# Squares moved from GpSimd to ScalarE, in place of the relu, in the last feed-forward of a four-part network

## The chip, the cores and the metric

The kernel runs on all 8 cores of one Trainium2 chip. Each core computes the first layer for the whole batch and the second layer for its own 4 of the 32 batches (1,024 of 8,192 tokens); the cores send each other nothing. The metric is the device time of the slowest core, in microseconds (us).

## The reference, cut to what matters

```
x = layernorm(x + scan_mixer(x))            # first layer: all 32 batches
x = layernorm(x + relu_squared_ffn(x))
x = layernorm(x + attention(x))             # second layer: own batches from here
x = layernorm(x + experts(x))

experts(x):                                 # 1,024 own tokens of width 128
  combine = router(x)                       # 32 experts, 6 chosen of 4 groups, weights by sigmoid
  h = square(relu(x @ up_w.T))              # 32 experts x 64 hidden units
  h = h * combine                           # one weight for an expert and a token
  out = h @ down_w                          # summed over the experts
  shared = square(relu(x @ shared_up.T)) @ shared_down.T   # 256 hidden units, no weight
  return out + shared
```

The change lies in the last part, `experts`, in `square(relu(..))`.

## The kernel before

All of the change is in `second_layer`, in its last stage. The hidden units (32 x 64 routed and 256 shared) are cut into `NB` = 18 slices of 128 units, 16 of them routed (`NRB`) and 2 shared; the tokens into 2 chunks of 512. That makes `NB2` = 36 blocks of 128 hidden units by 512 tokens, numbered `g` = 0 to 35 in the order of `BLOCKS`: blocks 0 and 1 are the shared slices of the first chunk, 2 to 17 its routed slices, 18 to 33 the routed slices of the second chunk, 34 and 35 its shared ones.

A block goes through these steps:

- **up(g)**, TensorE (lines 1085, 1086, 1148): three matmuls of 512 columns into one of three PSUM banks `U`. The bank must have been read by the relu of block g-3.
- **relu**, ScalarE (line 1251): from the bank into `r`, a ring of `NR` = 5 tiles that the profile calls relu.
- **square**: from `r` into `h2`, a ring of `NH` = 27 tiles that the profile calls relu_sq. `square_on_act` gives it to ScalarE (line 1257) for 13 of the 36 blocks, to GpSimd (line 1307) for 23.
- **weigh(g)**, VectorE (line 1426), routed blocks only: `h2` times the expert's weights, into a ring of 5 tiles `h` (the profile shows them by the names of dead tensors whose space they take: up_raw, squares, x_own_tok). For blocks 2 to 13 the weights come from PSUM, where **spread(g)** (TensorE, line 1164) has put them; its bank must have been released by weigh(g-2). For blocks 14 to 33 they come from SBUF (weights_wide), loaded by ten transfers from a copy of the weights in DRAM (combine_rows).
- **down(g)**, TensorE (line 1169): the product with the down weights, added up in one bank for each chunk.

Every engine walks the same list of steps, written out by hand: steps -24 to 38 on TensorE, ScalarE and GpSimd, 0 to 38 on VectorE. In steps -24 to 0 there is one up in each step, afterwards one in every second step until block 35 has been made in step 21 (`ups`). So 26 ups stand ahead of everything else; while TensorE makes them, VectorE computes the router (line 869 and those behind it, `Router.choose`). In step `SB` = 2 TensorE makes down(0) and down(1), transposes the combine weights (`R.turn`, line 918), and waits for their copy by ScalarE (`R.copy`, line 923, tile combine_ch), from which it makes the rows for DRAM (`gather`, line 1156) and the spreads. ScalarE copies the two sets of rows out in steps 2 and 4 (line 1266); SyncE sends them to DRAM (line 1061) and then issues the ten loads (line 1068), which queue behind both row transfers. weigh(g) stands in step g, down(g) in step g+3, so VectorE may run ahead of TensorE by as much as the ring `h` allows. In step 37 ScalarE normalises the first chunk (line 1274); the last two blocks go through `down_last` (line 1181), and the output of the second chunk follows.

`squared(eng, g)` is the wait for the square of block g: on one semaphore for ScalarE's squares, on another for GpSimd's. `square_free(eng, g)` is the wait for a free tile of `h2`; it is empty for blocks 0 to 26.

Of the kernel before, what the change touches and what calls it, by code (L numbers as in the profile page):

```python
# [9 lines left out]
ALU = mybir.AluOpType  # L10
ACT = mybir.ActivationFunctionType
AX = mybir.AxisListType

P = 128
# [5 lines left out]
CH = 512  # L20
# [13 lines left out]
NB = NRB + SHARED // P  # L34
# [891 lines left out]
def second_layer(nc, t, m, bank, out):  # L926
# [4 lines left out]
    with ExitStack() as ctx:  # L931
        sb = lambda n, s, d=F32: ctx.enter_context(nc.sbuf_tensor(n, s, d))
        sem = lambda n: ctx.enter_context(nc.semaphore(n))
# [9 lines left out]
        U, C, O, TK = [VP[0], VP[1], KP[0]], [KP[1], ST], QP, [GW, GW, GW, VP[1]]  # L943
# [17 lines left out]
        NB2, NR = OCH * NB, 5  # L961
        LEAD, LAG = 24, 3
        TURN = 4
        NH = LEAD + 3
        flat = lambda ap: ap.rearrange("p a b -> p (a b)")
        r = [sb(f"relu{k}", [P, CH]) for k in range(NR)]
        h = [flat(m["up_raw"][:, 3 * TT:4 * TT, :])] + [flat(m["sq"][:, a:a + TT, :]) for a in (SQ["Wd"], SQ["Wq"])] + [
            flat(m["tok"][:, :, :])[:, c * CH:(c + 1) * CH] for c in range(OCH)]
        h2 = [sb(f"relu_sq{k}", [P, CH]) for k in range(NH)]
# [22 lines left out]
        s_ss = [sem(f"square_sums3_{c}") for c in range(OCH)]  # L992
        s_ve, s_rstd, x3_turned, s_x3, s_xh, s_xl, lg_mm = (sem(n) for n in (
            "var3_done", "rstd3_done", "x3_turned", "x3_copied", "x3_hi_done", "x3_lo_done", "logits_mm"))
        u_mm, c_mm, s_r, s_h2, s_h2a, s_h, d_mm, s_o, o_turned = (sem(n) for n in (
            "up_mm", "weight_mm", "relu_done", "square_done", "square_act_done", "hid_done", "down_mm", "out_copied",
            "out_turned"))
        s_parts4, s_mv4, s_ve4, s_rstd4, d_half, s_rest, s_nmr4 = (sem(n) for n in (
            "parts4_done", "mv4_done", "var4_done", "rstd4_done", "down_half", "rest_done", "minus_mean_rstd4"))
# [16 lines left out]
        routed_before = lambda g: sum(1 for i in range(g) if routed(i))  # L1016

        TAPER, SLOW, LEAST = 2, 2, 3

        square_on_act = lambda g: g % 3 == 1 if g < LEAD else g % 5 in (0, 2)  # L1020
        count = lambda f, g: sum(1 for i in range(g) if f(i))

        def order(lead):

            return range(-lead, NB2 + LAG)

        def ups(g):

            ahead = lambda s: s + LEAD - min(LEAD - LEAST, max(0, s - TAPER + SLOW) // SLOW)
            return range(max(0, ahead(g - 1) + 1), min(ahead(g) + 1, NB2))  # L1030


        def squared(eng, g):

            if square_on_act(g):
                eng.wait_ge(s_h2a, count(square_on_act, g + 1))
            else:
                eng.wait_ge(s_h2, g + 1 - count(square_on_act, g + 1))

        def hidden(eng, g):  # L1040

# [6 lines left out]
        def square_free(eng, g):  # L1048

            if g >= NH and routed(g - NH):  # L1050
                eng.wait_ge(s_h, routed_before(g - NH) + 1)
            elif g >= NH:
                eng.wait_ge(d_mm, g - NH + 1)
# [161 lines left out]
        @block.scalar  # L1215
        def _(e):
            def weights_high(j):
                e.activation(cut("up_hi", j), cut("up_raw", j), ACT.Copy).then_inc(w_hi, 1)

            for j in range(HI_EARLY):  # L1220
                weights_high(j)
            e.wait_ge(dv, DV_END)
            for n, (c, bank, dst, done, b) in enumerate(((0, VP, v, s_v, 2), (1, VP, v, s_v, 2), (0, QP, q, s_q, 0),
                                                         (0, KP, k_, s_k, 1), (1, QP, q, s_q, 0), (1, KP, k_, s_k, 1))):
                need(e, raw_mm, n - OCH + 1)
                e.activation(dst[c][:, :], bank[c][:, :], ACT.Sigmoid, bias=aux[:, 3 + b:4 + b], scale=aux[:, b:b + 1]).then_inc(done, 1)
            for j in range(HI_EARLY, NW):
                weights_high(j)
            for c in range(OCH):
                e.wait_ge(m_mm, c + 1)  # L1230
                e.activation(mp[c][:, :, :], bq(MP[c][:, 0:BC * P]), ACT.Copy).then_inc(s_mp, 1)
            for k in range(TT):
                e.wait_ge(s_zz, k // HT + 1)
                e.activation(junk[0][:, k, :], z[0][:, k, :], ACT.Square, accum_out=ss[0][:, k:k + 1]).then_inc(s_ss[0], 1)
            for k in range(TT):
                e.wait_ge(s_rstd, k // HT + 1)
                e.activation(x3k[0][:, k, :], z[0][:, k, :], ACT.Copy, scale=rstd[0][:, k:k + 1]).then_inc(normed3[0], 1)
            for c in range(OCH):
                e.wait_ge(x3_turned, c + 1)
                e.activation(x3T[c][:, :], X3[c][:, :], ACT.Copy).then_inc(s_x3, 1)  # L1240
                e.activation(xh[c][:, :], X3[c][:, :], ACT.Copy).then_inc(s_xh, 1)
            for c in range(OCH):
                e.wait_ge(lg_mm, c + 1)
                e.activation(R.S[:, c * TT:(c + 1) * TT, :], LG[c][:, 0:TT * NE].rearrange("p (k c) -> p k c", k=TT),
                             ACT.Sigmoid).then_inc(R.s_S, 1)

            def relu(g):
                e.wait_ge(u_mm, g + 1)
                if g >= NR:
                    squared(e, g - NR)  # L1250
                e.activation(r[g % NR][:, :], U[g % 3][:, :], ACT.Relu).then_inc(s_r, 1)  # L1251

            def square(g):
                if square_on_act(g):
                    e.wait_ge(s_r, g + 1)
                    square_free(e, g)
                    e.activation(h2[g % NH][:, :], r[g % NR][:, :], ACT.Square).then_inc(s_h2a, 1)

            for g in order(LEAD):
                if g == SB:  # L1260
                    for c in range(OCH):
                        R.copy(e, CT, c)
                if g in (SB, SB + 2):
                    c = int(g > SB)
                    e.wait_ge(rows_mm, c + 1)
                    e.activation(cr[c][:, :], O[1][0:NE, :], ACT.Copy).then_inc(rows_out, 1)
                for b in ups(g):
                    relu(b)
                for b in ups(g - 1):
                    square(b)  # L1270
                if g - LAG == NB + TURN + 12:
                    for k in range(TT):
                        e.wait_ge(s_nmr4, k // HT + 1)
                        e.activation(x4[0][:, k, :], TK[0][:, k * P:(k + 1) * P], ACT.Identity, bias=nmr4[:, k:k + 1],
                                     scale=rstd4[0][:, k:k + 1]).then_inc(normed4[0], 1)

        @block.gpsimd
        def _(e):
            def weights_low(j):
                e.wait_ge(w_hi, j + 1)  # L1280
                e.tensor_tensor(cut("up_lo", j), cut("up_raw", j), cut("up_hi", j).bitcast(F32), ALU.subtract).then_inc(w_lo, 1)

            e.memset(power[:, :], -0.5).then_inc(power_set, 1)
            for j in range(LO_EARLY):
                weights_low(j)
            e.wait_ge(power_set, 1)
            e.wait_ge(dv, 8)
            e.tensor_tensor(st[:, 5, :], st[:, 4, :], power[:, 0:3], ALU.pow).then_inc(pw, 1)  # L1288
            e.wait_ge(dv, DV_END)
            for j in range(LO_EARLY, HI_EARLY):  # L1290
                weights_low(j)
            for c in range(OCH):
                own = m["tok"][:, c * TT:(c + 1) * TT, 0:D]
                e.tensor_tensor(own, own, m["bp_cen"][:, :].rearrange("p (a c) -> p a c", a=1).broadcast_to([P, TT, D]),
                                ALU.add).then_inc(own_ready, 1)
            for j in range(HI_EARLY, NW):
                weights_low(j)
            for n in range(NHALF):
                c, _, ts = half(n)
                e.wait_ge(s_ve, n + 1)  # L1300
                e.tensor_tensor(rstd[c][:, ts], ve[c][:, ts], power[:, 0:HT], ALU.pow).then_inc(s_rstd, 1)

            def square(g):
                if not square_on_act(g):
                    e.wait_ge(s_r, g + 1)
                    square_free(e, g)
                    e.tensor_tensor(h2[g % NH][:, :], r[g % NR][:, :], r[g % NR][:, :], ALU.mult).then_inc(s_h2, 1)  # L1307

            def root(n):
                c, _, ts = half(n)  # L1310
                e.wait_ge(s_ve4, n + 1)
                e.tensor_tensor(rstd4[c][:, ts], ve4[c][:, ts], power[:, 0:HT], ALU.pow).then_inc(s_rstd4, 1)

            for g in order(LEAD):
                for b in ups(g):
                    square(b)
                if g - LAG == NB + TURN + 4:
                    root(0)
                    root(1)
            root(NHALF - 2)  # L1320
            root(NHALF - 1)

# [203 lines left out]
```

## Time and profile before

| | |
|---|---|
| time, median of 3 runs | 212.97 us (212.28 to 213.46) |
| the profiled execution's own time | 211.27 us |
| its span on the slowest core (core 3) | 209.5 us |
| spans of the 8 cores | 208.2 to 209.5 us |
| mean granted TensorE clock of the 8 cores | 0.992 to 0.998 |
| busy share of TensorE, VectorE, ScalarE, GpSimd | 93%, 77%, 69%, 55% |

The span runs from the first to the last instruction of the profiled core; what the execution's time has beyond it lies before and after. Busy shares are means over the whole span. The second layer's part that the change touches lies in the last third of the span.

### The profile page before, as it was taken

How to read it: one execution, taken by the hardware profiler on the slowest of the kernel's cores; microseconds unless marked ns; L12 is line 12 of the kernel's file. 1: busy time of each engine (PE TensorE's matmuls, PEld its weight loads, DVE VectorE, ACT ScalarE, POOL GpSimd, SP SyncE). 2: the span in 40 equal slices, each digit the busy share in tenths (PEclk: the TensorE clock that was granted, in tenths of full speed). 3: DMA queues.
4: the chain of work that ended last, by engine and by line, in shares of the span. 5: the costliest groups of instructions: out<-in, count | busy, mean ns of one | idle time of the engine just before them, and what ended most of it. 6: DMA issues, size and time to landing. Idle time of an engine off the chain costs nothing. (4 is left out here: it accounts for less than half of the span.)

```text
span 209.5 us, 3985 instructions; the slowest of 8 cores (208.2 to 209.5 us)
## 1 busy us (share of the span) xinstructions
PE 195.4 (93%) x1195; PEld 145.2 (69%) x1195; DVE 162.2 (77%) x455; ACT 144.0 (69%) x431; POOL 115.8 (55%) x149
## 2 busy tenths in 40 slices
PE   7789999998999999999999988999999999999980
PEld 6536767876889988999988855778786454554450
DVE  1079769899998999999889955757996645798844
ACT  3157899877979998999986678678997723330200
POOL 7072234789745596876675438836998131231202
PEclk9999999999999999999999999999999999999998
DMA  4999963430140003200000000000000199998101
GB/s 70 282 301 303 268 249 78 84 64 3 39 104 13 2 0 87 68 3 0 0 2 3 2 0 0 5 2 0 0 0 3 25 175 217 215 217 180 40 14 50
DMA packets 9620, 16.58 MB, mean 79 GB/s; under 512 B 1786, under 2 KB 5854, under 8 KB 8958
## 3 DMA queue, kind: packets, MB, share of 16 engines
q1 hardware_dynamic: 9088, 15.80, 29.9%
q0 software_dynamic: 112, 0.39, 1.2%
q8 instruction: 10, 0.16, 0.3%
q10 hardware_dynamic: 398, 0.12, 0.3%
q14 instruction: 12, 0.10, 0.2%
HBM read 13.69 MB, written 0.66 MB: 68 GB/s over the span
## 5 line engine op out<-in xcount | busy, mean ns | idle before, releaser
L1307 POOL TENSOR_TENSOR relu_sq<-relu 128x512 f32<-128x512 f32 x23 | 24.6, 1089 | 23.6 <-ACT relu L1251 23.5
L1251 ACT ACTIVATE relu<-bank 128x512 f32<-128x512 f32 x36 | 20.6, 597 | 15.3 <-PE bank L1148 15.0
L521 ACT ACTIVATE x_tok<-bank,rstd 128x128 f32<-128x128 f32 x64 | 18.2, 366 | 3.2 <-issue 2.7
L134 POOL TENSOR_TENSOR norm_rstd<-norm_var_eps,norm_power 128x4 f32<-128x4 f32 x16 | 19.2, 1200 | 2.0
L777 POOL TENSOR_SCALAR var_eps<-square_sum 128x4 f32<-128x4 f32 x16 | 3.9, 244 | 29.7 <-ACT square_unused L513 29.7
L384 PE MATMUL bank<-squares,k_sq 128*128 128x128 f32 x128 | 17.9, 283 | 1.4 <-DVE k_sq L671 1.2
L786 POOL TENSOR_TENSOR diff<-x_ch_sb 128x512 f32<-128x512 f32 x16 | 18.3, 1141 | 1.2 <-ACT x_ch_sb L527 1.2
L149 ACT ACTIVATE x_tok<-z,norm_rstd 128x128 f32<-128x128 f32 x54 | 17.3, 402 | 1.9 <-POOL norm_rstd L134 1.9
L780 POOL TENSOR_TENSOR rstd<-var_eps,power 128x4 f32<-128x4 f32 x16 | 17.5, 1092 | 1.3
L404 PEld LDWEIGHTS bank<-x_tok 128*128 128x128 f32 x112 | 14.5, 191 | 5.3 <-issue 5.3
L1085 PE MATMUL bank<-x_hi,up_hi 128*128 128x512 f32 x36 | 17.8, 495 | 0.0
L513 ACT ACTIVATE square_unused<-bank 128x128 bf16<-128x128 f32 x64 | 17.1, 303 | 0.8 <-PE bank L346 0.6
L384 PEld LDWEIGHTS bank<-squares,k_sq 128*128 128x128 f32 x128 | 15.5, 191 | 2.8 <-DVE k_sq L671 2.5
L317 PE MATMUL bank<-wd_centered,x_ch 128*128 128x128 f32 x128 | 17.3, 278 | 0.0
L375 PEld LDWEIGHTS bank<-squares,xr 128*128 128x128 f32 x128 | 15.9, 192 | 1.9 <-issue 1.6
L375 PE MATMUL bank<-squares,xr 128*128 128x128 f32 x128 | 16.9, 275 | 0.0
L317 PEld LDWEIGHTS bank<-wd_centered,x_ch 128*128 128x128 f32 x128 | 15.6, 192 | 1.6 <-issue 0.8
L369 PE MATMUL bank<-xk,squares 128*128 128x512 f32 x32 | 16.4, 595 | 0.0
L513 ACT ACTIVATION_READ_ACCUMULATOR square_unused<-bank 128x1 f32 x64 | 15.1, 236 | 0.0
L663 DVE SCALAR_TENSOR_TENSOR xk<-diff,channel_columns,x_ch_sb 128x512 f32<-128x512 f32 x16 | 11.9, 745 | 3.8 <-POOL diff L786 3.5
L404 PE MATMUL bank<-x_tok 128*128 128x129 f32 x112 | 14.8, 276 | 0.0
L1148 PE MATMUL bank<-x_lo,up_hi 128*128 128x512 f32 x36 | 14.3, 397 | 0.0
(227 smaller groups left out, 500.5 us busy)
## 6 DMA issues: line engine op xcount, KB each, us to landing
weights_wide<-combine_rows SPq DMA_DIRECT2D x10, 512.0 KB, 14.4
x_ch<-in_xT SPq DMA_DIRECT2D x3, 1024.0 KB, 12.7
h_stacked<-h_hi SPq DMA_DIRECT2D x24, 64.0 KB, 2.0
up_raw<-in_up SPq DMA_DIRECT2D x1, 1152.0 KB, 18.2
dn<-in_dn SPq DMA_DIRECT2D x1, 1152.0 KB, 20.0
x_ch<-in_xT SPq DMA_DIRECT2D x2, 512.0 KB, 8.3
h_stacked<-h_lo SPq DMA_DIRECT2D x12, 64.0 KB, 2.0
out<-up_raw SPq DMA_DIRECT2D x4, 128.0 KB, 1.9
```

Source lines behind the costliest of these rows:

```text
L134: pool.tensor_tensor(self.rstd[par][:, :], self.ve[par][:, :], self.power[:, :], ALU.pow).then_inc(self.rstd_done, 1)
L317: last = e.matmul(Y[p][:, k * P:(k + 1) * P], xT[:, c * CH + k * P:c * CH + (k + 1) * P], wd[:, :], start=(k == 0), stop=False, skip_group ...
L375: last = e.matmul(RP[:, k * P:(k + 1) * P], xr[p][:, k * P:(k + 1) * P], sq("W_r"), start=True, stop=True)
L384: last = e.matmul(VP[:, k * P:(k + 1) * P], k2[p][:, k * P:(k + 1) * P], sq("W_v"), start=True, stop=True)
L404: last = e.matmul(GP[:, 0:D + 1], normed(c)[:, k, 0:D], normed(c)[:, k, :], start=(c == 0 and k == 0), stop=(c == NCH - 1 and k == TT - 1) ...
L513: e.activation(junk[:, k, :], Y[p][:, k * P:(k + 1) * P], ACT.Square, accum_out=ss[p][:, k:k + 1]).then_inc(s_ss, 1)
L521: e.activation(x1k[c % 3][:, k, :], Y[p][:, k * P:(k + 1) * P], ACT.Copy, scale=rstd1[p][:, k:k + 1]).then_inc(normed1, 1)
L780: e.tensor_tensor(rstd1[p][:, :], ve1[p][:, :], power[:, :], ALU.pow).then_inc(s_rstd1, 1)
L786: e.tensor_tensor(bv(diff[p][:, :]), x1T[p][:, :, 1:T + 1], x1T[p][:, :, 0:T], ALU.subtract).then_inc(s_diff, 1)
L1085: e.matmul(U[g % 3][:, :], m["up_hi"][:, j, :], xh[c][:, :], start=True, stop=False, skip_group_check=True)
L1251: e.activation(r[g % NR][:, :], U[g % 3][:, :], ACT.Relu).then_inc(s_r, 1)
L1307: e.tensor_tensor(h2[g % NH][:, :], r[g % NR][:, :], r[g % NR][:, :], ALU.mult).then_inc(s_h2, 1)
```

## The change

ScalarE writes each relu straight into the `h2` tile of its block, and squares that tile in place later; GpSimd makes no squares, and the ring `r`, the second semaphore and `square_on_act` go. The wait for a free `h2` tile moves from the square to the relu. When ScalarE squares is given by a new table, `squares(g)`: two squares in the steps before 0 (at `SHARED_AT` = -14 and -7, for the shared blocks 0 and 1), and from step 0 on the square of block g+2 in step g (with block 2 in step 0). The order of TensorE's and VectorE's instructions stays.

```diff
-        r = [sb(f"relu{k}", [P, CH]) for k in range(NR)]
...
-        square_on_act = lambda g: g % 3 == 1 if g < LEAD else g % 5 in (0, 2)
-        count = lambda f, g: sum(1 for i in range(g) if f(i))
+        SHARED_AT = (-14, -7)
+
+        def squares(g):
+
+            def through(s):
+                return sum(s >= at for at in SHARED_AT) if s < 0 else s + LEAST
+            return range(max(0, through(g - 1)), min(through(g), NB2))
...
         def squared(eng, g):
 
-            if square_on_act(g):
-                eng.wait_ge(s_h2a, count(square_on_act, g + 1))
-            else:
-                eng.wait_ge(s_h2, g + 1 - count(square_on_act, g + 1))
+            eng.wait_ge(s_h2, g + 1)
...
             def relu(g):
                 e.wait_ge(u_mm, g + 1)
-                if g >= NR:
-                    squared(e, g - NR)
-                e.activation(r[g % NR][:, :], U[g % 3][:, :], ACT.Relu).then_inc(s_r, 1)
+                square_free(e, g)
+                e.activation(h2[g % NH][:, :], U[g % 3][:, :], ACT.Relu).then_inc(s_r, 1)
 
             def square(g):
-                if square_on_act(g):
-                    e.wait_ge(s_r, g + 1)
-                    square_free(e, g)
-                    e.activation(h2[g % NH][:, :], r[g % NR][:, :], ACT.Square).then_inc(s_h2a, 1)
+                e.wait_ge(s_r, g + 1)
+                e.activation(h2[g % NH][:, :], h2[g % NH][:, :], ACT.Square).then_inc(s_h2, 1)
...
-                for b in ups(g - 1):
+                for b in squares(g):
                     square(b)
...
-            def square(g):
-                if not square_on_act(g):
-                    e.wait_ge(s_r, g + 1)
-                    square_free(e, g)
-                    e.tensor_tensor(h2[g % NH][:, :], r[g % NR][:, :], r[g % NR][:, :], ALU.mult).then_inc(s_h2, 1)
-
...
-            for g in order(LEAD):
-                for b in ups(g):
-                    square(b)
-                if g - LAG == NB + TURN + 4:
-                    root(0)
-                    root(1)
+            root(0)
+            root(1)
             root(NHALF - 2)
             root(NHALF - 1)
```

ScalarE, from the last ups of the lead to step 5, in the kernel before (relu is line 1251, square line 1257; line 923 copies the combine weights, line 1266 the rows for DRAM):

```order
L1251 ACTIVATE relu<-bank 128x512 x3
L1257 ACTIVATE relu_sq<-relu 128x512
L1251 ACTIVATE relu<-bank 128x512 x2
L923 ACTIVATE combine_ch<-bank 96x512 x2
L1266 ACTIVATE up_raw<-bank 32x512
L1257 ACTIVATE relu_sq<-relu 128x512
L1251 ACTIVATE relu<-bank 128x512
L1266 ACTIVATE up_raw<-bank 32x512
L1251 ACTIVATE relu<-bank 128x512
L1257 ACTIVATE relu_sq<-relu 128x512
```

The same place on ScalarE in the changed kernel (relu is line 1250, square line 1254, the rows line 1263):

```order
L1250 ACTIVATE relu_sq<-bank 128x512 x7
L1254 ACTIVATE relu_sq<-relu_sq 128x512
L1250 ACTIVATE relu_sq<-bank 128x512
L1254 ACTIVATE relu_sq<-relu_sq 128x512
L923 ACTIVATE combine_ch<-bank 96x512 x2
L1263 ACTIVATE up_raw<-bank 32x512
L1254 ACTIVATE relu_sq<-relu_sq 128x512
L1250 ACTIVATE relu_sq<-bank 128x512
L1254 ACTIVATE relu_sq<-relu_sq 128x512
L1263 ACTIVATE up_raw<-bank 32x512
L1254 ACTIVATE relu_sq<-relu_sq 128x512
L1250 ACTIVATE relu_sq<-bank 128x512
```

In the lead the squares (one behind every third relu) have gone but for two; between the last two relus and the copy of the combine weights stand the squares of blocks 2 and 3, and ahead of the second copy of rows the squares of blocks 4 and 5, then one square in each step.

ScalarE's end of the stage before, from the relus of blocks 28 to 30 on (line 1274 normalises the first chunk):

```order
L1251 ACTIVATE relu<-bank 128x512 x3
L1257 ACTIVATE relu_sq<-relu 128x512
L1251 ACTIVATE relu<-bank 128x512 x2
L1257 ACTIVATE relu_sq<-relu 128x512
L1251 ACTIVATE relu<-bank 128x512 x3
L1257 ACTIVATE relu_sq<-relu 128x512
L1274 ACTIVATE up_raw<-bank,norm_minus_mean_rstd,norm_rstd 128x128 x4
```

And in the changed kernel, from the relu of block 33 on (the normalising is line 1271):

```order
L1250 ACTIVATE relu_sq<-bank 128x512
L1254 ACTIVATE relu_sq<-relu_sq 128x512 x2
L1250 ACTIVATE relu_sq<-bank 128x512
L1254 ACTIVATE relu_sq<-relu_sq 128x512 x2
L1250 ACTIVATE relu_sq<-bank 128x512
L1254 ACTIVATE relu_sq<-relu_sq 128x512 x13
L1271 ACTIVATE up_raw<-bank,norm_minus_mean_rstd,norm_rstd 128x128 x4
```

Two squares now stand behind each relu, and 13 (blocks 23 to 35) behind the last one, ahead of the normalising.

## Rows read from the trace of the kernel before

**Rows 1.** TensorE's waits by releaser, 140 to 210 us: total, times, longest.
```profile
PE bank L1156 <- ACT combine_ch L923: 0.7, 1, 0.7
PE bank L1191 <- DVE x_own_ch L1437: 0.3, 1, 0.3
```

**Rows 2.** Stretch, us, busy of PE, PEld, DVE, ACT, POOL; clock, DMA share, GB/s.
```profile
141.87:159.84 17.97, 17.97 (x79) 14.51 (x79) 16.64 (x67) 17.49 (x34) 16.43 (x16) 1.00 0.00 0
...
163.43:177.44 14.01, 14.01 (x48) 7.16 (x47) 7.59 (x11) 5.75 (x11) 3.12 (x3) 1.00 0.69 147
177.44:187.09 9.65, 9.65 (x30) 5.29 (x29) 7.94 (x10) 2.83 (x5) 3.12 (x3) 1.00 1.05 216
187.09:201.26 14.17, 14.17 (x37) 6.47 (x37) 9.97 (x26) 2.73 (x6) 2.21 (x2) 1.00 0.50 108
```

**Rows 3.** The chain that ended last, merged: start, us, engine, output, line.
```profile
159.60 0.23 PE bank L1148
159.84 1.72 PE bank L1169 x4
161.55 0.46 PE bank L918 x8
162.03 0.60 ACT combine_ch L923
...
166.81 0.22 PE bank L1164
...
176.74 0.23 PE bank L1086
...
191.82 9.44 PE bank L1169 x22
```

**Rows 4.** Groups from 140 to 210 us: busy, mean ns | idle before, releaser.
```profile
L1307 POOL TENSOR_TENSOR relu_sq<-relu 128x512 f32<-128x512 f32 x23 | 24.6, 1089 | 23.6 <-ACT relu L1251 23.5
L1251 ACT ACTIVATE relu<-bank 128x512 f32<-128x512 f32 x36 | 20.6, 597 | 15.3 <-PE bank L1148 15.0
L1257 ACT ACTIVATE relu_sq<-relu 128x512 f32<-128x512 f32 x13 | 8.1, 625 | 0.1
```

**Rows 5.** Timeline of TensorE and its weight loads: start, us, [idle before <-releaser].
```profile
160.96 0.12 PEld L918 LDWEIGHTS bank<-identity_bf,combine_parts 128*96 128x96 bf16 x1 [0.24 <-DVE combine_parts L913]
...
163.73 0.39 PE L1148 MATMUL bank<-x_lo,up_hi 128*128 128x512 f32 x1
```

**Rows 6.** Timeline of ScalarE, lead and steps 0 to 5.
```profile
159.49 1.08 ACT L1251 ACTIVATE relu<-bank 128x512 f32<-128x512 f32 x2
...
162.03 1.08 ACT L923 ACTIVATE combine_ch<-bank 96x512 bf16<-96x512 bf16 x2 [1.47 <-PE bank L918]
...
164.75 0.59 ACT L1266 ACTIVATE up_raw<-bank 32x512 f32<-32x512 f32 x1
```

**Rows 7.** Timeline of VectorE: two router operations, then weighs.
```profile
143.40 0.94 DVE L876 TENSOR_TENSOR sum_across<-pair_max 128x64 f32<-128x64 f32 x1
144.27 0.21 DVE L877 TENSOR_TENSOR sum_within<-pair_sum 128x64 f32<-128x64 f32 x1
...
164.39 1.37 DVE L1426 TENSOR_TENSOR squares<-bank,relu_sq 128x512 f32<-128x512 f32 x2 [0.23 <-PE bank L1164]
165.99 0.69 DVE L1426 TENSOR_TENSOR x_own_tok<-bank,relu_sq 128x512 f32<-128x512 f32 x1 [0.23 <-PE bank L1164]
167.07 0.69 DVE L1426 TENSOR_TENSOR x_own_tok<-bank,relu_sq 128x512 f32<-128x512 f32 x1 [0.39 <-PE bank L1164]
...
195.51 0.68 DVE L1426 TENSOR_TENSOR x_own_tok<-weights_wide,relu_sq 128x512 f32<-128x512 f32 x1
```

**Rows 8.** Busy time just after the loads' traffic ended, columns as in rows 2.
```profile
193.00:194.00 1.00, 1.00 (x4) 0.52 (x3) 0.97 (x4) 0.00 (x0) 1.00 (x1) 1.00 0.08 18
```

**Rows 9.** Timeline of ScalarE at the end of the stage.
```profile
187.13 0.60 ACT L1251 ACTIVATE relu<-bank 128x512 f32<-128x512 f32 x1 [1.81 <-PE bank L1148]
...
196.30 1.51 ACT L1274 ACTIVATE up_raw<-bank,norm_minus_mean_rstd,norm_rstd 128x128 f32<-128x128 f32 x4 [7.92 <-DVE norm_minus_mean_rstd L1454]
```

More of the change, by code:

```diff
@@ L994, in second_layer @@
             "var3_done", "rstd3_done", "x3_turned", "x3_copied", "x3_hi_done", "x3_lo_done", "logits_mm"))
-        u_mm, c_mm, s_r, s_h2, s_h2a, s_h, d_mm, s_o, o_turned = (sem(n) for n in (
-            "up_mm", "weight_mm", "relu_done", "square_done", "square_act_done", "hid_done", "down_mm", "out_copied",
+        u_mm, c_mm, s_r, s_h2, s_h, d_mm, s_o, o_turned = (sem(n) for n in (
+            "up_mm", "weight_mm", "relu_done", "square_done", "hid_done", "down_mm", "out_copied",
             "out_turned"))
```

## The prediction

> **What bounds the kernel now.** The change touches only the last stage of the second layer, so I read the trace from 140 us on. First who makes TensorE wait there: in 70 us there are two waits, 0.7 us for ScalarE's copy of the combine weights and 0.3 us at the very end [rows 1]. Then the busy time by stretch: TensorE is busy for the whole of the lead (141.87 to 159.84), of the steps with spreads (163.43 to 177.44), of the last steps with ups (to 187.09) and of the downs alone (to 201.26), at a granted clock of 1.00 [rows 2]. Then the chain that ended last: from the last up through two downs (1.72 us) and the transposes (0.46 us) to ScalarE's copy (0.60 us), then TensorE without a break until 201.26 [rows 3]. So TensorE's own work sets the time, and the other engines have a say in four ways only: the copy of the combine weights, a weigh that comes too late for a spread or a down, a relu that is late to free its bank, and the chain behind the last down.
>
> **What goes.** GpSimd loses 23 squares of 1,089 ns, 24.6 us of busy time [rows 4]. They lie beside TensorE's work, which hides them wholly: no wait of TensorE ended with a weigh or a relu [rows 1], so their removal is worth 0 on the path. If that cover were gone, one late square would cost TensorE at most its 1.1 us.
>
> **What comes.** ScalarE gets 23 more squares. No row shows a square made in place; the nearest are ScalarE's square of the same shape from the ring, 625 ns, the relu with 597 ns as the lower end, and GpSimd's 1,089 ns as the upper [rows 4]. I take 0.63 us, since engine, function and shape are the same, and add durations end to end, although neighbours overlap a little (two relus take 1.08 us, not 1.19 [rows 6]); that errs on the late side.
>
> In the lead ScalarE loses six of its eight squares; it was busy for 17.49 of 17.97 us [rows 2], and falls by some 3.8 us. TensorE waited for no relu there, so nothing is gained. From step 3 on a pair of steps asks of ScalarE one relu and two squares, 0.60 + 2 x 0.63 = 1.86 us. TensorE gives it more: six ups (blocks 26 to 31) in the 14.01 us and four (32 to 35) in the 9.65 us [rows 2], which is 2.3 and 2.4 us for each pair.
>
> **The copy of the combine weights** is the one place where ScalarE stands on the path, and the change puts two squares ahead of it. The last up ends at 159.84 (its third matmul starts at 159.60 [rows 3]) and an up takes 17.97 / 26 = 0.69 us [rows 2], so relu(24) can start at 159.15. With square(2), relu(25) and square(3) behind it ScalarE is through at 159.15 + 2 x 0.60 + 2 x 0.63 = 161.61. TensorE's transposes end at 161.55 + 0.46 = 162.01 [rows 3], and the copy started at 162.03, after 1.47 us of idling [rows 6]. 0.4 us are left; cost 0. At 1,089 ns a square it would be 0.5 us late, and TensorE with it.
>
> **Weighs in steps 2 to 6.** Now squares are made just ahead of their weighs. ScalarE is through with its copies at 162.03 + 1.08 + 0.59 = 163.70 [rows 6]; then square(4) to 164.33, relu(26) to 164.93 (its up ended at 163.96, 0.23 us after 163.73 [rows 5]), square(5) to 165.56, the second copy of rows to 166.15, square(6) to 166.78. The weighs of blocks 4, 5 and 6 started at 165.07 (the second of two that end at 165.76), 165.99 and 167.07 [rows 7]: margins of 0.7, 0.4 and 0.3 us. Behind VectorE there is more: weigh(4) holds up spread(6), at 166.81 in the chain [rows 3], only if it starts later than 0.69 us before, 166.12; so square(4) may be 1.8 us late. Cost 0.
>
> **The loads of the weights.** The second copy of rows ends at 166.15 in place of 164.75 + 0.59 = 165.34 [rows 6]. Its transfer and, queued behind it on SyncE, all ten loads start 0.8 us later. Before, their traffic was over by 193.0 (a DMA share of 0.08 in the next microsecond [rows 8]), and the first weigh of the last group, block 30, started at 195.51 [rows 7]. 2.5 us are spare. Then the eleven downs from 191.82 take 9.44 us [rows 3], so down(30) starts at 191.82 + 7 x 0.86 = 197.83, another 1.6 us behind that weigh's end. Cost 0.
>
> **The end.** The last relu ends at 187.73; 13 squares of 0.63 us take until 195.9, and the normalising of the first chunk, queued behind them, started at 196.30 [rows 9], when its input came. Cost 0. The relu's new wait for a free tile asks for down(0) in block 27 and the like, long done; the last roots on GpSimd keep their place.
>
> **VectorE and GpSimd.** The router's sum over 128x64 took 0.94 us at 143.40, while GpSimd squared, and its like 0.21 us at 144.27 [rows 7]. So VectorE will be through with the router some microseconds sooner. TensorE has no use for that: its transposes stand behind 26 ups and two downs, and the first starts in the chain where the last down ends [rows 3]. If the 0.24 us noted at its weight load [rows 5] were a wait for the router, that would be the whole gain. The Trainium skill, page "SBUF — State Buffer", section "Who interferes with whom", says that a VectorE instruction with two SBUF inputs contends with a GpSimd instruction that reads SBUF, and that the loser blocks. The two rows agree; by that rule weighs from SBUF get shorter too, and the sum stays the same, since no weigh is waited for.
>
> **The sum.** 0 for each part: the span stays at 209.5 us and the execution at 211.27, 1.77 us around it. That execution lay 0.8% below the median of the runs shown, 212.97; to that median I add 0 and get 213.0 us.
>
> **The rivals.**
>
> *ScalarE becomes the bound (slower).* If a square in place takes longer, because it reads what the same engine has just written, ScalarE's queue from 163.70 on decides: one copy, 10 relus and 32 squares (blocks 4 to 35) have to be done when TensorE reaches the last two blocks at 201.26. (201.26 - 163.70 - 0.59 - 6.0) / 32 = 0.97 us is the point. At 1,089 ns it is 32 x 0.12 = 3.8 us late, with the 0.5 us at the copy 4.3, so 217.3 us. For it: ScalarE's relus and squares grow from 20.6 + 8.1 = 28.7 us [rows 4] to some 43, and no row shows the operation. Against it: 625 ns leave a third of that time unused, and most squares read a tile written steps earlier. Chance 0.07. [...]
>
> *GpSimd's traffic had slowed TensorE (faster).* A matmul of an up takes 0.23 us in the chain, that of a spread, with as many columns, 0.22 [rows 3]. If the difference came from the traffic of 23 squares and fell away, 108 matmuls would save 0.01 us each, 1.1 us: 211.9 us. Against it: the pitch is 0.23 in the lead, where GpSimd is busy for 16.43 of 17.97 us, and 0.23 at 176.74, in a stretch where it is busy for 3.12 of 14.01 [rows 2, 3]. Chance 0.05.
>
> *The router had held TensorE up (a little faster).* At most the 0.24 us above: 212.7 us, not told from no change. Chance 0.04.
>
> **How the numbers follow.** No change 0.84, the rivals 0.07, 0.05 and 0.04. A measurement of this kernel tells about 0.5% from no change, 1.06 us. Faster: 0.05 for the second rival and 0.04 for runs that scatter (the profiled execution is 0.8% below the median), 0.09. Slower: 0.07. Same: 0.84. The range goes from 211.4, near the profiled execution's own time, to 214.0, 0.5% above the median; the faster rival at 211.9 lies inside it, the slower one at 217.3 outside, with 0.07, and some scatter.
>
> **What the profile would show.** Right: TensorE's waits from 140 us on stay at 0.7 and 0.3 us; squares in place at about 0.63 us; ScalarE idle ahead of the copy of the combine weights; the loads over by about 194; router operations near 0.21 us where they were near 0.94; VectorE idle for some microseconds more ahead of the first weigh. Wrong: a wait of TensorE for a weigh or a relu, a copy of the combine weights later than the transposes, squares above 0.97 us, or another pitch of the ups.

## The result, and the profile after

The changed kernel took 215.07 us (median of 9 runs, 212.56 to 243.72), the kernel before 212.28 us on the same chip (9 runs, 211.00 to 213.46). The ratio is 1.0092, 95% interval [1.0054, 1.0129]: slower, by some 2.0 us. Executions that ran disturbed, as 243.72 us with one die at a lower clock, are left out of all ratios here, and of the medians and ranges of spans and of the time outside them. The two medians above differ by 2.8 us, the means of the runs that are kept by 1.9.

The profiled execution took 215.40 us. Spans of the cores, with the mean granted TensorE clock:

```profile
core 3: 208.3 us, clock 0.991
core 4: 209.3 us, clock 0.996
core 5: 212.3 us, clock 0.987
...
core 7: 208.4 us, clock 0.998
```

Seven cores lie where they lay before (208.2 to 209.5). Core 5 is 3 us longer, and even so 215.40 - 212.3 = 3.1 us lie outside the longest span, against 1.77 before. These two are the places to look at, for the stage that was changed has not got longer. Here are TensorE's waits from 140 us on, on core 5 (total, times, longest), which answer [rows 1]:

```profile
PE bank L1156 <- ACT combine_ch L923: 0.7, 1, 0.7
PE bank L1191 <- DVE x_own_ch L1424: 0.3, 1, 0.3
```

The same two waits to a tenth of a microsecond, and no new one. The lead and the steps with spreads, on core 5 (columns as in [rows 2]; core 5 runs 2.83 us later than the core of [rows 3], by the start of the two downs before the transposes, 162.67 against 159.84):

```profile
144.70:162.60 17.90, 17.90 (x79) 14.54 (x79) 9.77 (x68) 15.85 (x29) 0.00 (x0) 1.00 0.00 1
166.20:180.20 14.00, 14.00 (x48) 7.13 (x47) 7.60 (x11) 9.43 (x19) 0.00 (x0) 1.00 0.57 137
```

TensorE is as busy as before; ScalarE falls in the lead from 17.49 to 15.85 us, and rises in the steps from 5.75 to 9.43. The page's groups of GpSimd's roots, of the relu and of the square in place (busy us, mean ns | idle before, releaser), which answer [rows 4]:

```profile
L1303 POOL TENSOR_TENSOR norm_rstd<-norm_ve,power 128x2 f32<-128x2 f32 x4 | 3.6, 902 | 64.1 <-DVE norm_ve L1435 64.1
L1250 ACT ACTIVATE relu_sq<-bank 128x512 f32<-128x512 f32 x36 | 21.3, 598 | 9.7 <-PE bank L1148 7.9
L1254 ACT ACTIVATE relu_sq<-relu_sq 128x512 f32<-128x512 f32 x36 | 20.4, 620 | 0.0
```

ScalarE's own timeline at the copy of the combine weights and at the end of the squares (start, us, [idle before <-releaser]):

```profile
163.49 0.63 ACT L1254 ACTIVATE relu_sq<-relu_sq 128x512 f32<-128x512 f32 x1
164.87 1.08 ACT L923 ACTIVATE combine_ch<-bank 96x512 bf16<-96x512 bf16 x2 [0.74 <-PE bank L918]
...
190.48 6.87 ACT L1254 ACTIVATE relu_sq<-relu_sq 128x512 f32<-128x512 f32 x13
199.16 1.51 ACT L1271 ACTIVATE up_raw<-bank,norm_minus_mean_rstd,norm_rstd 128x128 f32<-128x128 f32 x4 [1.82 <-DVE norm_minus_mean_rstd L1441]
```

And VectorE's first router sum over 128x64, which answers [rows 7]:

```profile
146.25 0.23 DVE L876 TENSOR_TENSOR sum_across<-pair_max 128x64 f32<-128x64 f32 x1
```

**Core 5's 3 us** arose in the first layer, in code that the change doesn't touch. Its first input came late: TensorE waited 2.78 us for x_ch, core 4's 0.79 us. TensorE's timeline on core 5 and on core 4, in this order:

```profile
9.80 1.07 PE L303 MATMUL bank<-x_ch,w_delta_b 128*32 128x256 f32 x16 [2.78 <-DMA x_ch<-in_xT]
8.23 1.07 PE L303 MATMUL bank<-x_ch,w_delta_b 128*32 128x256 f32 x16 [0.79 <-DMA x_ch<-in_xT]
```

From 19 to 23 us core 5's granted clock was then 0.57, the mean of a stretch in which it fell to the lower of its two levels (1.2 GHz), and core 4's 1.00 (the stretch on core 5, then on core 4):

```profile
19.00:23.00 4.00, 4.00 (x33) 2.08 (x36) 3.21 (x7) 1.76 (x11) 1.77 (x2) 0.57 0.72 201
19.00:23.00 4.00, 3.79 (x49) 2.65 (x41) 3.26 (x7) 3.50 (x11) 1.77 (x2) 1.00 0.64 188
```

Such a core occurs with the kernel before too: in 17 of the 21 executions of it that are kept in the second job the slowest core had a mean clock below 0.99. I take it for a draw: the slowest span of the changed kernel has a median of 212.0 us in this job and of 210.6 in the second (c_after below).

**The time outside the span** is the second place. A window may lie behind the last instruction, and then shows what the DMA engines still moved. First the kernel before on core 3, whose last instruction ended at 209.5, then the changed kernel on core 5, 212.3: the first microsecond behind the end, the second, and 1.4 us more (the last three columns are clock, DMA share and GB/s).

```profile
209.50:210.50 1.00, 0.00 (x0) 0.00 (x0) 0.00 (x0) 0.00 (x0) 0.00 (x0) 0.50 0.02 8
210.50:211.50 1.00, 0.00 (x0) 0.00 (x0) 0.00 (x0) 0.00 (x0) 0.00 (x0) 0.50 0.00 0
211.50:212.90 1.40, 0.00 (x0) 0.00 (x0) 0.00 (x0) 0.00 (x0) 0.00 (x0) 0.99 0.00 0
```

```profile
212.30:213.30 1.00, 0.00 (x0) 0.00 (x0) 0.00 (x0) 0.00 (x0) 0.00 (x0) 0.50 0.02 8
213.30:214.30 1.00, 0.00 (x0) 0.00 (x0) 0.00 (x0) 0.00 (x0) 0.00 (x0) 0.50 0.03 8
214.30:215.70 1.40, 0.00 (x0) 0.00 (x0) 0.00 (x0) 0.00 (x0) 0.00 (x0) 0.52 0.05 12
```

Before, 8 KB are moved behind the end (8 GB/s for 1 us) and then nothing; the records of that core stop 2.03 us behind its last instruction. After, another 8 KB follow, and then 16 KB (12 GB/s for 1.4 us, about 17 KB). The trace's DMA records give these transfers their queues: the 8 KB are instruction loads of queue q14, the 16 KB one of queue q8, the two instruction queues of the page. On core 5 the second q14 load starts 1.81 us behind the last instruction and takes 0.53 us; the q8 load starts at 2.23, takes 1.09 us and ends at 3.32, which is where that core's records stop. In both profiled executions the records of the slowest core stop 0.24 us beyond the execution's own time. The same holds for the profiled executions of all fourteen runs in this document: on the core whose records stop last, they stop 0.24 or 0.25 us beyond the time. So **here the execution ends when this load has ended**. In c_after and v_ring the core that ends last is not the one with the longest span, so the time outside the longest span measures the late load only roughly. That queue q8 is TensorE's is an inference, shown by the experiments with TensorE's program below.

All 8 cores of the changed kernel have the second q14 load behind the end, cores 1, 5 and 7 the q8 load too; no core of the kernel before has either. Inside the span the page counts one load less on each of the two queues; on core 5 the late q8 load is the tenth. Kernel before, then after:

```profile
q8 instruction: 10, 0.16, 0.3%
q14 instruction: 12, 0.10, 0.2%
```

```profile
q8 instruction: 9, 0.15, 0.3%
q14 instruction: 11, 0.09, 0.1%
```

### The profile page after: what moved, and what is told of

It reads as the page before. It is cut to its first block and busy times, and to the rows that moved or that the text cites. A ratio compares the mean times of both kernels' runs of the same rounds, so it can differ in the third digit from the quotient of the medians.

```text
span 212.3 us, 3954 instructions; the slowest of 8 cores (208.3 to 212.3 us)
## 1 busy us (share of the span) xinstructions
PE 196.6 (93%) x1195; PEld 145.6 (69%) x1195; DVE 152.6 (72%) x455; ACT 156.8 (74%) x454; POOL 91.2 (43%) x126
## 5 line engine op out<-in xcount | busy, mean ns | idle before, releaser
L1303 POOL TENSOR_TENSOR norm_rstd<-norm_ve,power 128x2 f32<-128x2 f32 x4 | 3.6, 902 | 64.1 <-DVE norm_ve L1435 64.1
L1250 ACT ACTIVATE relu_sq<-bank 128x512 f32<-128x512 f32 x36 | 21.3, 598 | 9.7 <-PE bank L1148 7.9
L1254 ACT ACTIVATE relu_sq<-relu_sq 128x512 f32<-128x512 f32 x36 | 20.4, 620 | 0.0
L384 PEld LDWEIGHTS bank<-squares,k_sq 128*128 128x128 f32 x128 | 15.5, 191 | 2.8 <-DVE k_sq L671 2.5
```

Of the source, the lines that this page charges most:

```text
L384: last = e.matmul(VP[:, k * P:(k + 1) * P], k2[p][:, k * P:(k + 1) * P], sq("W_v"), start=True, stop=True)
L1250: e.activation(h2[g % NH][:, :], U[g % 3][:, :], ACT.Relu).then_inc(s_r, 1)
L1254: e.activation(h2[g % NH][:, :], h2[g % NH][:, :], ACT.Square).then_inc(s_h2, 1)
```

## The experiments

Each was run in five rounds beside the kernel before. The table has the ratio to it with its interval; medians of the slowest core's span and of the execution's time less that span ("outside", with its smallest and largest); and, in the profiled execution, the cores of 8 with a q8 load behind the last instruction. The kernel before had 1.74 to 1.92 us outside in each of the 88 runs of it that are kept in the four jobs.

| kernel | ratio | slowest span | outside | q8 load late |
|---|---|---|---|---|
| changed, first job | 1.0092 [1.0054, 1.0129] | 212.0 | 3.07 (2.16 to 3.33) | 3 |
| c_before | 0.9975 [0.9923, 1.0027] | 210.1 | 1.80 (1.74 to 1.84) | 0 |
| c_after | 1.0030 [0.9977, 1.0082] | 210.6 | 2.90 (2.10 to 3.38) | 4 |
| v_ring | 1.0043 [0.9995, 1.0090] | 211.3 | 2.96 (2.00 to 3.28) | 4 |
| v_unused | 0.9983 [0.9951, 1.0016] | 210.8 | 1.81 (1.76 to 1.92) | 0 |
| p16 | 1.0038 [0.9998, 1.0079] | 210.9 | 1.83 (1.74 to 2.92) | 0 |
| p4 | 1.0076 [1.0040, 1.0112] | 210.8 | 3.27 (2.55 to 3.79) | 3 |
| t16 | 1.0072 [1.0040, 1.0104] | 211.5 | 2.88 (1.94 to 3.23) | 1 |
| p28 | 1.0107 [1.0061, 1.0153] | 212.5 | 1.92 (1.78 to 2.16) | 5 |
| pe16 | 1.0041 [1.0007, 1.0075] | 211.0 | 2.03 (1.77 to 2.11) | 0 |
| pe48 | 1.0017 [0.9979, 1.0055] | 210.8 | 2.05 (1.89 to 2.14) | 0 |
| b_pe48 | 1.0039 [1.0006, 1.0073] | 211.5 | 1.79 (1.75 to 1.87) | 0 |
| p16_pe48 | 1.0031 [1.0000, 1.0061] | 211.5 | 1.80 (1.76 to 1.94) | 0 |

**c_before and c_after.** The two kernels once more, without an edit.

> The kernel before itself, in the place of a candidate. Theory A (the time was lost at the kernel's start, where nothing was changed: one core's first loads came late and its TensorE clock fell for some 3 us; how often that happens is chance or the place in the series): ratio 1.000 within 0.006 if it is chance, near 1.009 if it is the place in the series. Theory B (the change itself, through memory layout, program length or GpSimd's absence, makes such starts more frequent): ratio 1.000 within 0.004. Rival C (the last stage got slower): 1.000.

> The changed kernel once more. Theory A by chance: ratio below 1.005 this time, with as many cores at a mean clock of 0.987 as the kernel before has. Theory B: 1.009 again, most runs with one or more cores at 0.987 and a span of 210.5 to 212 us. Rival C: 1.009, with spans of all eight cores longer than 209.5 us.

The slowest spans now agree (the kernel before had 210.8 in that job), while the time outside again differs by 1.1 us. So part of the first job's 2.0 us was not repeated, which fits a draw of slow cores, and 1.1 us is repeated. In c_after's trace 7 of the 8 cores have a second q14 load behind the end. The ratio alone, with an interval of half a per cent each way, would not have told this; the time outside the span does, since it scatters by 0.1 us in the kernel before.

**v_ring.** The ring of relu tiles is still allocated, and used by nothing:

```
         h2 = [sb(f"relu_sq{k}", [P, CH]) for k in range(NH)]
+        r = [sb(f"relu{k}", [P, CH]) for k in range(NR)]
```

> The changed kernel with the relu ring's five tiles still set aside, unused, so that every tile of the last stage has its old place in memory. If the layout is what makes bad starts more frequent (theory B, layout): ratio 1.000 within 0.004. Theory B by program length or by GpSimd's idleness: 1.009. Theory A: as the changed kernel.

2.96 us outside, as in the changed kernel: where the tiles lie in SBUF isn't the cause.

**v_unused.** GpSimd makes 23 products of 128x512 again, at the old places in its order, and nobody reads them. The ring is set aside again to hold them, and a memset fills the one tile that they read; the change is otherwise whole. The edit, cut to GpSimd's part:

```
+            e.memset(r[0][:, :], 1.0).then_inc(s_unused, 1)
+            n_unused = 1
+            for g in order(LEAD):
+                for b in ups(g):
+                    if not (b % 3 == 1 if b < LEAD else b % 5 in (0, 2)):
+                        e.wait_ge(s_r, b + 1)
+                        e.wait_ge(s_unused, max(1, n_unused - 2))
+                        e.tensor_tensor(r[1 + n_unused % 4][:, :], r[0][:, :], r[0][:, :], ALU.mult).then_inc(s_unused, 1)
+                        n_unused += 1
...
```

> The changed kernel with the ring set aside and GpSimd making 23 products of 128x512 that nobody uses, at the places of its old squares: program length, layout and GpSimd's traffic as before, only ScalarE's part of the change is left. Theory B by program length or by GpSimd's traffic: ratio 1.000 within 0.004. If ScalarE's part alone does it: 1.009. Theory A: as the changed kernel.

1.81 us outside and a ratio of 0.9983: the extra time is gone although ScalarE makes all 36 squares. So the move to ScalarE by itself shows no cost; what costs is that something is missing on GpSimd. Behind the last instruction of core 3, at 211.3, the picture is that of the kernel before:

```profile
211.30:212.30 1.00, 0.00 (x0) 0.00 (x0) 0.00 (x0) 0.00 (x0) 0.00 (x0) 0.50 0.03 8
212.30:213.30 1.00, 0.00 (x0) 0.00 (x0) 0.00 (x0) 0.00 (x0) 0.00 (x0) 0.50 0.00 0
```

**p16, p4 and t16** ask whether it is GpSimd's work or its instructions: memsets of one column, 16 (p16) or 4 (p4) ahead of the first root, or 16 behind the second (t16). They write to a tile `fill` that nobody reads. The edit of p16, without that tile:

```
+            for i in range(16):
+                e.memset(fill[:, i:i + 1], 0.0)
             root(0)
             root(1)
```

> The changed kernel with 16 memsets of one column on GpSimd, ahead of its first root, on a tile nobody reads; they run in some 2 us around 140 us, and GpSimd idles for 52 us behind them as in the changed kernel. Theory D (the extra time lies outside the span: GpSimd's shorter program reaches the load of its last piece of instructions only at the kernel's end, some 1.2 us): time beyond the slowest span 1.8 us in place of 2.9, 12 transfers on the instruction queue q14 in place of 11, ratio 1.000 within 0.005. Rival E (GpSimd's long idleness costs the time at the end): 2.9 us beyond the span, 1.003 to 1.009.

> The same with 4 memsets. Theory D: either as the changed kernel (2.9 us beyond the span, 11 transfers) or as before (1.8 us, 12 transfers), and the two go together; nothing between. Rival E: 2.9 us whatever the number of transfers.

> The changed kernel with the 16 memsets behind GpSimd's second root, at about 195 us, so that its long wait is the same and its program as long as with the memsets in front. Theory D: the load of instructions comes at 195 us, still inside the span; 1.8 us beyond the span, 12 transfers, ratio 1.000 within 0.005. Rival E: 2.9 us beyond the span. If a load needs GpSimd idle and the span ends too soon: between.

p16 does no work worth the name, and GpSimd idles as long as in the changed kernel, yet 6 of the 10 runs that are kept have 1.74 to 1.83 us outside, and the page again counts 12 q14 loads in the span. The other four have 2.56 to 2.92, where theory D had said 1.8; the trace is of one of the six, so it does not show what came late in the four. p4 has 11 and 2.55 us or more outside in all 12 runs. That speaks for the loads and against the idleness, but does not settle it: t16, with 12 loads in the span, has 2.88 us, where D had said 1.8 and E 2.9. Its late piece is another one: core 1, whose last instruction ended at 211.5, has no second 8 KB, and still the 16 KB of q8.

```profile
211.50:212.50 1.00, 0.00 (x0) 0.00 (x0) 0.00 (x0) 0.00 (x0) 0.00 (x0) 0.50 0.03 8
212.50:213.50 1.00, 0.00 (x0) 0.00 (x0) 0.00 (x0) 0.00 (x0) 0.00 (x0) 0.50 0.00 0
213.50:214.90 1.40, 0.00 (x0) 0.00 (x0) 0.00 (x0) 0.00 (x0) 0.00 (x0) 0.60 0.04 12
```

So two loads have to be told apart: the q14 load, which I take for GpSimd's, since 16 memsets there bring it into the span, and the q8 load.

**p28, pe16, pe48 and b_pe48.** p28 has 28 memsets at the place of p16's. pe16 and pe48 leave GpSimd as the change has it, and give TensorE 16 or 48 small matmuls behind its last transpose, where it has nothing else to do; b_pe48 does that to the kernel before. The edit of pe48:

```
             turn(NHALF - 2)
             turn(NHALF - 1)
+            for i in range(48):
+                e.matmul(C[0][0:8, 0:8], m["identb"][:, 0:8], m["identb"][:, 0:8], start=True, stop=True,
+                         skip_group_check=True)
```

> The changed kernel with 28 one-column memsets on GpSimd ahead of its third-norm-to-fourth-norm wait, which gives GpSimd as many instructions as before (229). Theory F (closing load): after the last profiled instruction each engine clears its semaphores by instructions that must be loaded; in the changed kernel the piece that holds GpSimd's falls behind the last instruction (1.84 us, 0.4 us long), the closing part of every core grows from 2.03 to 2.30 us, and on some cores a 16 KB load of TensorE's, begun 2.23 us behind the last instruction, falls inside it and has to end: 3.1 to 3.3 us. With GpSimd's length restored: closing part 2.03 us on all eight cores, no TensorE load behind the end, 1.75 to 1.85 us outside the slowest span in all runs, ratio 0.997 to 1.003. Theory E (GpSimd idle for 50 us before the end is what costs): 2.5 to 3.3 us outside as in the changed kernel, ratio 1.005 to 1.009.

> The changed kernel with 16 matmuls of 8 x 8 on TensorE behind its last transpose (32 instructions, where it has nothing else to do for 5 us). Theory F: GpSimd's late piece stays, so the closing part stays at 2.30 us or more; TensorE's 16 KB load comes 32 instructions earlier by its own count, and if that takes it out of the closing part the time outside the slowest span falls from 2.9 to 2.06 us, else it stays at 2.9 to 3.3. Theory E (GpSimd's idleness alone): 2.9 us, unchanged. Theory H (TensorE's own load alone makes all of the extra): 1.8 us once it is out of the way.

> The same with 48 such matmuls (96 instructions). Theory F: 2.06 us outside the slowest span if TensorE's load has left the closing part, with GpSimd's late piece still there; E: 2.9 us; H: 1.8 us. Span unchanged (208 to 212 us), as the matmuls end before the last stores do.

> The kernel before with the 48 small matmuls at TensorE's end. Theory F: 1.75 to 1.85 us outside the slowest span and ratio 0.997 to 1.003, unless the move itself brings TensorE's load into the 2.03 us of the closing part, which would show as 2.5 to 3.3 us and as a 16 KB load behind the last instruction. Theory E: 1.8 us, since GpSimd works as before. Theory H: anything, by where the load then falls.

pe16 and pe48 decide it. The q8 load started at 202.1 to 205.0 us on each of their 16 cores, none behind the end, and the time outside fell from 2.9 to 2.03 and 2.05 us. Theory F had said 2.06, E 2.9 and H 1.8. The changed kernel was not run beside them in that job: the 2.9 us are c_after's, from the second job. The 48 matmuls cost the span nothing, since they end at 205.38, 4 us ahead of the core's last instruction. Here they are on core 6 of pe48, and then the windows behind its end at 209.6:

```profile
203.67 0.44 PE L1191 MATMUL bank<-squares,x_own_ch 128*128 128x128 f32 x2 [0.30 <-DVE x_own_ch L1427]
204.04 1.34 PE L1215 MATMUL bank<-identity_bf 128*8 128x8 bf16 x48
```

```profile
209.60:210.60 1.00, 0.00 (x0) 0.00 (x0) 0.00 (x0) 0.00 (x0) 0.00 (x0) 0.50 0.02 8
210.60:211.60 1.00, 0.00 (x0) 0.00 (x0) 0.00 (x0) 0.00 (x0) 0.00 (x0) 0.50 0.03 8
211.60:213.00 1.40, 0.00 (x0) 0.00 (x0) 0.00 (x0) 0.00 (x0) 0.00 (x0) 0.89 0.00 0
```

The second 8 KB is still there, the 16 KB are gone. Of the 1.1 us, then, about 0.85 is the q8 load (2.9 to 2.05) and about 0.25 the late q14 load (2.05 to 1.79). Since instructions added on TensorE move the q8 load, q8 is its queue: all 32 cores of the four kernels that have them (pe16, pe48, b_pe48, p16_pe48) have ten q8 loads inside the span, while every other kernel has cores with nine. b_pe48 stays at 1.79 us, as F said; its ratio of 1.0039 lies above F's 1.003 and comes from the spans.

p28 went against F's account of how the two hang together. Its q14 loads are in time, but five of its 8 cores have TensorE's load behind the end, three of them from 0.97 to 1.25 us behind it. The longest span, 212.8, is core 7's, whose load starts at 0.97 us and is over at 2.06, as its windows behind the end show (the first holds 24 KB, q14's 8 and q8's 16):

```profile
212.80:213.80 1.00, 0.00 (x0) 0.00 (x0) 0.00 (x0) 0.00 (x0) 0.00 (x0) 0.50 0.10 25
213.80:214.80 1.00, 0.00 (x0) 0.00 (x0) 0.00 (x0) 0.00 (x0) 0.00 (x0) 0.50 0.00 0
```

That execution has 1.8 us outside, as the kernel before has: here a load that is over when the closing part (the 2.03 us of records behind the last instruction) ends anyway costs nothing. Cores 1 and 5 have theirs at 2.2 us, but their records stop at 213.5 and 213.7 us, ahead of core 7's at 214.9. So F's rule, that TensorE's load comes in only because GpSimd's lengthens the closing part, does not hold: t16 and p28 show that it also comes alone. The slowest spans of p28 were long as well (212.5, in six runs), for which I have no cause.

**p16_pe48**, the change with both paddings, was run for the sum of the two parts.

> The changed kernel with both paddings: 16 one-column memsets on GpSimd (its last piece then came in time) and 48 matmuls of 8 x 8 at TensorE's end (its last 16 KB load then began at 202 to 204 us and not behind the last instruction). Theory F2 (two loads of the closing part, 0.27 us for GpSimd's and about 1 us for TensorE's, each set by where its engine's instructions end): 1.75 to 1.85 us outside the slowest span in most runs and at most 2.1 in the rest, no TensorE load behind the last instruction on any core, ratio 0.997 to 1.003: the change is free. Theory E (GpSimd's idleness) or a cost of the change inside the span: 1.003 to 1.006 at least, with 2.0 us or more outside. Chance alone (the extra time of the changed kernel is a matter of the draw): values between 1.8 and 3.3 us in one and the same job.

1.80 us outside (1.76 to 1.94 in 12 runs), no q8 load behind the end and no second q14 load, as F2 said; at core 5, whose last instruction ended at 210.1:

```profile
210.10:211.10 1.00, 0.00 (x0) 0.00 (x0) 0.00 (x0) 0.00 (x0) 0.00 (x0) 0.50 0.03 8
211.10:212.10 1.00, 0.00 (x0) 0.00 (x0) 0.00 (x0) 0.00 (x0) 0.00 (x0) 0.50 0.00 0
212.10:213.50 1.40, 0.00 (x0) 0.00 (x0) 0.00 (x0) 0.00 (x0) 0.00 (x0) 0.99 0.00 0
```

Its ratio of 1.0031 [1.0000, 1.0061] lies at the edge of F2's 0.997 to 1.003 and comes from the spans (211.5 against 211.0 in that job). Whether the change leaves something there stays open: over the four jobs of experiments the slowest span of the kernels with the change has a mean 0.33 us above that of the kernels without (100 and 108 runs, 95% interval of some 0.1 to 0.6), but two kernels whose stage is that of before, c_before and b_pe48, lie 0.7 us below and 1.1 us above the kernel before of their own jobs. No kernel here beats the one before.

## Why the prediction was wrong

**The step that failed is the sum**: "the span stays at 209.5 us and the execution at 211.27, 1.77 us around it". The 1.77 us were carried over as a constant, and they are none. They hold the closing part, which lasts until the last instruction load behind the end is done, and the change, by taking instructions out of GpSimd's program, brought two loads behind the last instruction: some 0.25 us for a piece on q14 and some 0.85 us for TensorE's 16 KB, together the 1.1 us that were repeated. In the same way the step **What goes** was wrong: the 23 squares were worth 0 inside the span, but their removal cost 1.1 us outside it. An instruction load that falls behind the end would have shown it, but was not among the signs that the prediction named; it looked from 140 us to the end of the span.

The steps inside the stage, against the trace on core 5:

- **The square in place**: 0.63 us taken, 620 ns measured, on all 36. The bounds of 597 and 1,089 ns held it.
- **The rival in which ScalarE becomes the bound**: not it. It needed 0.97 us a square. The slower side got its 0.07 from this mechanism alone, and the time came out there by another, which none of the rivals was.
- **ScalarE in the lead**: it was to fall by some 3.8 us and fell by 1.6 (17.49 to 15.85). Six squares of 625 ns were taken off end to end, but the 34 operations before had overlapped: 0.51 us each, against 0.55 for the 29 after. TensorE waits for no relu in either, so the miss costs nothing.
- **The copy of the combine weights**: 0.4 us to spare was worked out, 0.74 us were measured; neighbours overlap (13 squares take 6.87 us, 0.53 each). It starts right behind the transposes (164.39 + 0.46), and TensorE's wait stays at 0.7 us.
- **Weighs and loads**: no wait of TensorE for a weigh. The twenty weighs from SBUF take 13.4 us in place of 15.5, shorter as the prediction had it. Traffic over some 194.2 us on the scale of before, 193.8 forecast; ScalarE's squares are done at 194.5, forecast 195.9.
- **The router**: its sum over 128x64 took 0.23 us, as forecast, where it had taken 0.94 [rows 7], and VectorE was busy for 9.77 us of the lead where it had been for 16.64 [rows 2]. TensorE had no use for it, as the step said, and the rival in which the router held TensorE up is out, as the waits are unchanged.
- **The rival in which GpSimd's traffic had slowed TensorE**: not it. The lead's 79 matmuls take 17.90 us (17.97 in [rows 2]), the 48 of the steps 14.00 (14.01), without that traffic; v_unused, with it, lies within 0.5% of the kernel before.

Of the first job's 2.0 us the rest, some 0.7 to 0.9 us, I put down to the draw of slow cores in the first layer. With that job drawn like the second, the time would have been 213.6 us (c_after's median over the same selection), inside the range of 211.4 to 214.0 and yet with the extra 1.1 us in it: a range that holds the time doesn't show that the mechanism was known.

**What stays open.** What decides when TensorE's last load is issued, and on which cores it falls behind the end: the same program has it at 198 to 204 us on some cores of the kernel before and not at all in the records of others; in the 40 core records of the changed kernel, c_after, v_ring, p4 and t16 it was late on 15, 14 of them cores with odd numbers; and a change to GpSimd's program alone moves it: in v_unused none of the 8 cores has a tenth q8 load at all. That GpSimd's count of instructions is the rule is refuted by t16 and p28.

## What to carry to other kernels

An execution's time less the slowest core's span is a measurement of its own: in the kernel before it scatters over 0.2 us, where the times of its last job but one run from 210.56 to 214.89. Compare it first when an edit that should be free is not, and look with windows behind the last instruction for late transfers, on every core, since the core that ends last need not have the longest span. An edit that only removes or moves instructions can shift an engine's instruction loads; where two kernels differ by about a microsecond and by no wait, some idle instructions at an engine's end tell whether that is it (16 sufficed on TensorE; on GpSimd 4 were too few).

## What was not expected of the hardware

Instruction loads are hidden inside the span: in the kernel before TensorE is busy without a gap from 187.09 to 201.26 us [rows 2], while a q8 load runs from 199.1 us for 1.39. Behind the last instruction one cost only what it lasted beyond the closing part. The kernel before has a q14 load there too, done 0.94 us behind core 3's last instruction, and its records stop at 2.03; core 5's q8 load in the changed kernel ends at 3.32 us, and the execution with it. Late loads took 0.9 to 1.5 us for 16 KB on q8 and 0.3 to 0.6 us for 8 KB on q14. The Trainium skill, page "Runtime: NRT & Kernel Launch", section "Instruction fetch mechanics", says that each engine's instruction memory is refilled in 16 KiB blocks over a queue that its sequencer drives, at a cost that is mostly hidden. The trace agrees on the 16 KB for q8 (9 loads, 0.15 MB) and on the hiding inside the span; q14 moves 8 KB at a time, and behind the end a load was not hidden, as pe16 shows with its 0.85 us.

GpSimd's products slow VectorE down: with the same 455 instructions VectorE is busy for 152.6 us in the changed kernel and 162.2 us in v_unused, where GpSimd multiplies again. The first lines of the two pages, after and then v_unused:

```profile
PE 196.6 (93%) x1195; PEld 145.6 (69%) x1195; DVE 152.6 (72%) x455; ACT 156.8 (74%) x454; POOL 91.2 (43%) x126
```

```profile
PE 196.3 (93%) x1195; PEld 145.2 (69%) x1195; DVE 162.2 (77%) x455; ACT 156.5 (74%) x454; POOL 116.1 (55%) x150
```

The 23 products of 1.09 us each go with 9.6 us more on VectorE, and no wait of TensorE grew by it.
